# Graph convolutions on one core: slots released and arrivals relayed per eight blocks instead of four, TensorE and VectorE waiting once per four items

**Trace summary.** One profiled execution on the slowest core, in us unless ns is written; L12 is line 12 of the kernel. 1 busy time (PEld: TensorE's weight loads), 2 busy tenths in 40 slices (PEclk: granted clock), 3 DMA queues, 4 the chain that ended last, 5 costly groups with the idle time before them and its releaser, 6 DMA issues.

```text
span 5693.3 us, 62300 instructions
## 1 busy us (share of the span) xinstructions
PE 3780.1 (66%) x13751; PEld 2790.0 (49%) x13751; DVE 2196.3 (39%) x6067; ACT 1944.9 (34%) x4712; POOL 2843.6 (50%) x2838
## 2 busy tenths in 40 slices
PE   3655556777697899999355555555655555555669
PEld 2333335565587688888233333333433333333458
DVE  6443345565465411111333333333433333332741
ACT  6333332222354322222333333333433333333532
POOL 2666665565400133333466666666266666666013
PEclk6776778899896999999666666676866667666769
DMA  3333336666697244444533333333233333333212
GB/s 102 108 108 107 107 109 186 198 209 196 199 299 229 87 111 111 111 111 102 149 90 91 92 90 91 91 90 90 83 92 90 90 92 91 91 90 92 73 55 33
DMA packets 322754, 660.31 MB, mean 116 GB/s; under 512 B 60683, under 2 KB 143051, under 8 KB 322278
## 3 DMA queue, kind: packets, MB, share of 16 engines
q0 software_dynamic: 148960, 365.25, 22.4%
q1 hardware_dynamic: 173446, 291.08, 16.9%
HBM read 488.94 MB, written 175.00 MB: 117 GB/s over the span
## 4 chain that ended last, share of the span: by engine, by line
PE 21%; issue 13%; another core or an unknown queue 6%; DVE 6%; ACT 2%; DVEq 2%; DMA 1%; SPq 0%; POOL 0%; POOLq 0%; ACTq 0%
PE bank L1947 16%; DVE reg_b L1465 4%; PE bank L1893 2%; PE bank L1905 1%; PE bank L1865 1%; ACT reg_a L847 1%; DVEq L330 1%; ACT reg_a L857 1%; DVEq L1465 1%; DVE small L918 1%; DVEq L1463 0%; DMA conv_rows<-work 0%; PE bank L1928 0%; PE bank L1855 0%
## 5 line engine op out<-in xcount | busy, mean ns | idle before, releaser
L1947 PE MATMUL bank<-work,reg_a 128*128 x3520 | 1345.0, 534 | 1148.1 <-issue 899.3
L698 POOL DMA_INDIRECT work<-conv_rows,tables x1662 | 1571.5, 946 | 965.7 <-issue 490.0
L1947 PEld LDWEIGHTS bank<-work,reg_a 128*128 128x128 f32 x3520 | 852.3, 263 | 1640.9 <-issue 1513.4
L1465 DVE TENSOR_TENSOR reg_b<-reg_b,bank 128x257 f32 x1760 | 745.2, 423 | 1663.4 <-remote 580.3
L658 POOL DMA_INDIRECT messages<-work,small x880 | 894.6, 1017 | 558.0 <-ACT work L768 265.6
L1804 PE MATMUL bank<-reg_b,reg_a 128*128 x1760 | 602.4, 481 | 490.4 <-issue 287.6
L857 ACT ACTIVATE reg_a<-reg_a,ones 128x512 f32<-128x512 f32 x440 | 316.1, 718 | 1503.9 <-remote 729.9
L768 ACT ACTIVATE work<-bank,tables 128x256 f32<-128x256 f32 x880 | 399.3, 474 | 1010.7 <-PE bank L1804 574.0
L1804 PEld LDWEIGHTS bank<-reg_b,reg_a 128*128 128x128 f32 x1760 | 369.0, 233 | 696.4 <-issue 654.2
L847 ACT ACTIVATE reg_a<-iota,tables 128x128 f32<-128x128 f32 x1760 | 562.6, 391 | 46.7 <-DVEq L1603 13.1
L669 POOL DMA_INDIRECT work<-expert_in_rows,slot_t x112 | 111.6, 997 | 685.0 <-DVEq L1376 393.3
(11 more groups left out here) (386 smaller groups left out, 3951.6 us busy)
## 6 DMA issues: line engine op xcount, KB each, us to landing
reg_b<-messages SPq DMA_DIRECT2D x290, 258.0 KB
reg_a<-in_L_ffn_W_dram SPq DMA_DIRECT2D x56, 1024.0 KB, 4.9
work<-messages SPq DMA_DIRECT2D x128, 258.0 KB, 3.6
reg_a<-item_rows SPq DMA_DIRECT2D x110, 256.0 KB
work<-conv_rows,tables POOLq DMA_INDIRECT x1662
b_rows<-messages SPq DMA_DIRECT2D x96, 258.0 KB
messages<-work,small POOLq DMA_INDIRECT x880
conv_rows<-work SPq DMA_DIRECT2D x14, 896.0 KB, 4.0
```

Source lines behind the costliest of these rows:

```text
L698: g.indirect_dma_start(GC[:, u, 0:D], None, table, bass.IndirectOffsetOnAxis(ap=BSRC[:, b_:b_ + 1], axis=0)).then_inc(z(f"conv_in{u // 4}" ...
L1465: v.tensor_tensor(acc, acc, ps[i % 8][:, 0:D + 1], ALU.add).then_inc(z("conv_add"), 1)
L1947: pe.matmul(ps[i % 8][:, 0:D + 1], OHP[:, i % OHR, :], GCf[:, bass.ds(offs[i % 4], D + 1)], start=True, stop=True).then_inc(z(f"{tag}_mm"), 1)
```

**Timings so far.**

| what | value |
|---|---|
| time, median of 3 runs | 5707.43 us (5701.0 to 5711.45) |
| the profiled execution's own time | 5694.91 us |
| its span | 5693.3 us |
| PE busy | 3780.1 us (66%) |
| DVE busy | 2196.3 us (39%) |
| ACT busy | 1944.9 us (34%) |
| POOL busy | 2843.6 us (50%) |
| L1947, product of an item (PE) | 3520 instructions, 1345.0 us, 534 ns each |
| L1465, addition of an item (DVE) | 1760 instructions, 745.2 us, 423 ns each |
| L698, gather of a block (POOL) | 1662 instructions, 1571.5 us, 946 ns each |

**Task.**

```python
def _gcn_conv(x, src, dst, W, b):          # used twice, W1 and W2
    deg_out = jnp.maximum(segment_sum(ones, src, N), 1.0)
    deg_in = jnp.maximum(segment_sum(ones, dst, N), 1.0)
    h = (x * (deg_out ** (-0.5))[:, None]) @ W
    m = jax.ops.segment_sum(h[src], dst, num_segments=N)
    return m * (deg_in ** (-0.5))[:, None] + b
...
x = x + weighted_segment_sum(_layernorm(x))    # stage 1
x = x + mixture_of_experts(_layernorm(x))      # stage 2
h = relu(_gcn_conv(_layernorm(x), ...)); x = x + layer_norm(_gcn_conv(h, ...))   # stage 3
x = x + ffn_of_chosen_rows(_layernorm(x))      # stage 4
```

**Modification.** SyncE's groups grow from four blocks to eight: six groups of slots become three, and AHEAD goes from three groups (12 blocks) to two (16 blocks). GpSimd waits for free slots once per eight gathers. TensorE waits for one-hot matrices and for free banks once per four items, in each case for what the last of the four needs. VectorE waits for four products before it adds the first of them.

```diff
-        AHEAD = 3
-        assert AHEAD < UC // 4
+        AHEAD = 2
+        assert AHEAD < UC // 8 and UC % 8 == 0
...
             def arrived(tag, k):
 
-                sp.wait_ge(z(f"conv_in{k % (UC // 4)}"), gathered(tag, k))
-                sp.sem_inc(z(f"{tag}_landed"), min(4, NBLK - 4 * k))
+                sp.wait_ge(z(f"conv_in{k % (UC // 8)}"), gathered(tag, k))
+                sp.sem_inc(z(f"{tag}_landed"), min(8, NBLK - 8 * k))
 
             def relays(tag):
 
                 for k in range(AHEAD):
                     arrived(tag, k)
-                for k in range(NB4 - AHEAD):
-                    if k < NB4 - UC // 4:
-                        sp.wait_ge(z(f"{tag}_mm"), sp.value_load(ROW_L[:, k:k + 1], min_val=1, max_val=NI))
-                        sp.sem_inc(z(f"{tag}_free"), 4)
+                for k in range(NBC - AHEAD):
+                    if k < NBC - UC // 8:
+                        sp.wait_ge(z(f"{tag}_mm"), sp.value_load(ROW_L[:, 2 * k + 1:2 * k + 2], min_val=1, max_val=NI))
+                        sp.sem_inc(z(f"{tag}_free"), 8)
                     arrived(tag, k + AHEAD)
...
-                    if b_ >= UC and b_ % 4 == 0:
-                        pool.wait_ge(z(f"{tag}_free"), b_ - UC + 4)
+                    if b_ >= UC and b_ % 8 == 0:
+                        pool.wait_ge(z(f"{tag}_free"), b_ - UC + 8)
                     g.indirect_dma_start(GC[:, u, 0:D], None, table,
                                          bass.IndirectOffsetOnAxis(ap=BSRC[:, b_:b_ + 1], axis=0)
-                                         ).then_inc(z(f"conv_in{u // 4}"), 16)
+                                         ).then_inc(z(f"conv_in{u // 8}"), 16)
...
-                    v.wait_ge(z(f"{tag}_mm"), i + 1)
+                    if i % 4 == 0:
+                        v.wait_ge(z(f"{tag}_mm"), i + 4)
...
-                    pe.wait_ge(z("conv_oh"), CONV[tag] * NI + i + 1)
-                    if i >= 8:
-                        pe.wait_ge(z("conv_add"), CONV[tag] * NI + i - 7)
+                    if i % 4 == 0:
+                        pe.wait_ge(z("conv_oh"), CONV[tag] * NI + i + 4)
+                        if i >= 8:
+                            pe.wait_ge(z("conv_add"), CONV[tag] * NI + i - 4)
```

More of the change, by code:

```diff
@@ L74, in gnn_program @@
     NB4 = -(-NBLK // 4)
+    NBC = -(-NBLK // 8)
     assert UM % 8 == 0 and UC % 4 == 0 and NI % 8 == 0
@@ L430, in gnn_program @@
         CONV = dict(p1=0, p2=1)
-        AHEAD = 3
-        assert AHEAD < UC // 4
+        AHEAD = 2
+        assert AHEAD < UC // 8 and UC % 8 == 0
         def gathered(tag, g):
-            each = [16 * min(4, NBLK - 4 * k) for k in range(NB4)]
-            return CONV[tag] * sum(each[g % (UC // 4)::UC // 4]) + sum(each[g % (UC // 4):g + 1:UC // 4])
+            each = [16 * min(8, NBLK - 8 * k) for k in range(NBC)]
+            return CONV[tag] * sum(each[g % (UC // 8)::UC // 8]) + sum(each[g % (UC // 8):g + 1:UC // 8])
         def expert(engine, j):
```

**Effect.** Change in run time: +0.31%.

The changed kernel took 5725.55 us (median of 15 runs, 5705.18 to 5738.80) against 5707.43 us for the kernel before, a ratio of 1.0031 with a 95% interval of 1.0019 to 1.0042: slower by 18 us. In a later session, beside the kernel before again, it was 1.0039 (1.0022 to 1.0055). The direction of the prediction held and the time lies in its range, near the lower end, but the rise of 230 us that it gave as the likeliest was thirteen times too large.

A forecast was written before the change was run, and what follows sets the result against it. GpSimd was taken to bound both convolutions through gathers and late slot release; between 156 us more (longer stops) and some 500 us more (latency-bound loop), 230 us more was likeliest, giving 5940 us, range 5700 to 6220.

The forecast's parts named there:

- the rise of 230 us: Whole kernel: likeliest case, set between 156 us and some 500 us more, nearer the first; gives 5940 us.
- The waits taken from TensorE and VectorE lie off the path: Convolutions: TensorE and VectorE drain blocks about twice as fast as they are gathered, so their waits don't set the time.
- A group of eight is free 2.7 us later, so about 90 waits of 5.6 us replace 121 of 2.9 us, 156 us more: GpSimd's slot waits: a group is free only when its last item is done; sum 504 us instead of 348.
- If the loop is bound by latency, 16 blocks take 27.8 us instead of 22.8, some 500 us more: Gather and release loop: if latency alone bounds it, 5 us more of issue inside it adds some 500 us.
- 1.25 us a block, 1039 us if no slot is missing: GpSimd's gathers: 0.95 us each plus 0.30 us to the next, over 831 blocks, before 348 us of slot waits.
- The other side: Software queue drains steadily, slot waits mirror its backlog, lighter waits save a little: about 5695 us; faster by over 0.2%, 0.13.

The follow-up runs named there:

- slots always free: The kernel before, with SyncE releasing slots without waiting for products and TensorE multiplying by a fixed piece of another table: 6619.60 us, ratio 1.1691.

**Why the prediction was right in direction and wrong in size.**

**Main cause of the measured outcome.** Since the change, TensorE waits for the last of four banks before it starts the first of four items, and SyncE releases slots only for eight blocks at a time. Together these two can put the product that a release waits for behind a bundle that TensorE has not been allowed to start, and such a stop of GpSimd lasts about 7 us instead of 5. With TensorE's waits put back to once per item, and all else of the change kept, the kernel took 5668.4 us against 5686.6 us for the changed one on the same chip: the ratio to the kernel before fell from 1.0039 to 1.0008, the sum of GpSimd's stops from 339.2 to 329.8 us, and its stops over 6 us from three to none. Groups of eight alone measured 0.9972 and the bundled waits alone 0.9988, on another chip, so neither half made the kernel slower by itself.

The long stop can be read in the timeline of the changed kernel from 2946 us:

```profile
2946.09 2.09 DVE L1467 TENSOR_TENSOR reg_b<-reg_b,bank 128x257 f32 x4 [11.02 <-remote]
...
2948.42 1.22 PE L1950 MATMUL bank<-work,reg_a 128*128 x2 [9.71 <-DVE reg_b L1467]
...
2950.07 0.95 POOL L699 DMA_INDIRECT work<-conv_rows,tables  x1 [7.09 <-SPq L581]
```

All eight banks hold products that were started by 2938.4, and the release needs the ninth. VectorE sees the first of the eight at 2946.09 and adds four (2.09 us); only then does TensorE start the ninth, which ends at 2949.64; SyncE's release follows at 2949.68 and GpSimd at 2950.07, after 7.09 us. The same case in the kernel with TensorE's waits once per item:

```profile
3117.47 2.09 DVE L1467 TENSOR_TENSOR reg_b<-reg_b,bank 128x257 f32 x4 [10.58 <-remote]
...
3118.14 1.22 PE L1949 MATMUL bank<-work,reg_a 128*128 x2 [7.79 <-DVE reg_b L1467]
...
3119.66 0.94 POOL L699 DMA_INDIRECT work<-conv_rows,tables  x1 [4.97 <-SPq L581]
```

TensorE starts 0.67 us after VectorE instead of 2.33 us, since one addition is enough, and GpSimd's stop is 2.1 us shorter. In an ordinary stop of the changed kernel, 3.31 us long, the release waits for a product that is long done. Stops over 6 us stand in the traces of the changed kernel alone, five and three of them.

They do not make up the whole rise. First to last gather grew by 9.5 us over both convolutions in either session, and the tails behind the last gathers by 8.2 and 5.5 us, which makes up the 17.6 and 15.0 us by which the convolutions are longer. About 5 us of it is the gathers' own time, 1662 times 3 ns, which shows wherever VectorE's waits are bundled, and part of the tails does too: they were 36.7 us with TensorE's waits put back and 39.9 us with the bundled waits alone, against 33.0 and 34.6 us before.

**"The waits taken from TensorE and VectorE lie off the path": wrong in a way that mattered.** Taking them away gains nearly nothing (0.9988 alone), as said. But the waits were not only taken away, they were made stricter, and that puts them on the path when they meet the coarse release. TensorE was also said to wait most likely for arrivals; in the kernel before, from 3000 to 3600 us, arrivals ended 21.2 us of its idle time and free banks 30.2 us, and for most of it the profile names nothing.

**"A group of eight is free 2.7 us later, so about 90 waits of 5.6 us replace 121 of 2.9 us, 156 us more": wrong.** This is the step that failed, and the length of a stop is the term: 5.6 us were forecast and 3.4 us measured. There are 108 stops with 363.2 us in all instead of 121 with 348.0 us, 15 us more; in the last session the sum rose by only 3 us, from 336.3 to 339.2. With groups of eight alone there were 100 stops of 3.6 us, and the kernel was not slower (0.9972). The prediction took a stop to last until TensorE has worked off what is left of a group. Most stops are 2.5 to 3.7 us long in every kernel, and they last because the signal of a product that is already done is seen only when GpSimd has paused: in the stop at 3310 us of the changed kernel the products that it waited for had ended by about 3306.1, and their signals were seen at about 3313.4. That pause costs nearly the same whether four slots or eight hang on it. With 16 slots instead of 24 the stops stayed 12 or 16 gathers apart and the kernel measured 0.9968, where stops of 3 us in each 8 gathers, as fewer slots would bring if slots were the limit, would have made it about 290 us slower (an estimate).

So the direction and the range were met by luck. The coarser release, which the prediction priced at 156 to 500 us, cost nothing when it was alone; the 18 us come from its meeting with waits that the prediction had put at nothing.

**"If the loop is bound by latency, 16 blocks take 27.8 us instead of 22.8, some 500 us more": wrong.** Sixteen gathers took 23.3 us in the changed kernel and 23.2 us in the kernel before. The last landing seen comes 2.7 us after a group's last gather starts, so no gather's latency filled the 10 us of a group in flight. The 230 us given as likeliest stand between the two prices, of which neither came.

**"1.25 us a block, 1039 us if no slot is missing": wrong.** With slots always free the gathers started every 1.37 us on average, 1136 us from first to last, so only 68 of the 1204 us that the stage takes are to be had from stops at all, if that kernel, whose products read another table, can stand for this one.

**The other side, "the queue drains at a rate of its own and the waits only mirror it":** right that the sum of the stops hardly depends on how slots are handed back, wrong in that no data is queued; what is late is the sight of TensorE's signals.

**Shown and not shown.** Shown is that products are seen late while gathers run and promptly when they don't: with slots always free, one addition per 5.6 us during the gathers and one per 0.80 us after them, and 957 us more in all. Through what part of the chip a gather holds up these signals is not shown, and that the products themselves are not late rests on the starts of the products behind them, since the ends are modelled. TensorE's waits for banks and for one-hot matrices were put back together; that the banks are the costly ones is read from its idle time alone, of which free banks ended 693 us in the changed kernel (148 us before) and one-hot matrices 134 us (53 us before). Groups of eight with TensorE's waits bundled and VectorE's per item were not run. The two halves were timed on one chip and the whole in other sessions, and of the 18 us between the changed kernel and the one with TensorE's waits put back the traces show 9.6 us in the convolutions. Also open is why groups of eight alone came out 0.28% faster, and whether VectorE's bundled wait beside them costs anything: 1.0008 lies within 0.2% of the kernel before, and the two were measured in different sessions.

**What to carry to other kernels.**

Don't read a stop by the semaphore that ends it alone: look when the work behind the signal was done. If it was done long before, the wait is for the signal, and the group size changes little (348 us of stops with groups of four, 359 us with groups of eight alone). Bundling waits to the last of a group is not free where another engine releases resources on a product inside that group; test the halves of such a change each by itself and together, since here two harmless halves made a slower whole. And a wait that looks like waste can be what keeps an engine from starving others: without the 336 us of GpSimd's stops the kernel was 957 us slower.

**What the runs showed of the hardware that was not expected.**

- A stream of indirect gathers without pause holds back the signals of TensorE's products: 125 items in 700 us with gathers running, 664 in 530 us without. In the kernel before, with a stop of about 3 us in each 12 to 16 gathers, they get through.
- In the kernels that pause, queue instructions of TensorE, mostly under 0.25 us, often last about 0.70 us: 702 of them in the convolutions of the kernel before, register loads left out. Moving four items' waits to one place takes them to 5 with groups of eight and to 7 without, and saves no time (0.9988). They do not go with the late signals: in the kernel whose gathers never pause, where the signals are latest, only one lasts over 0.6 us. What makes them long is open.
- The 0.30 us between two gathers have room for other work of GpSimd: a memset between each two gathers left their pitch at 1.25 us.
- The granted clock of TensorE rose from 0.68 to 0.73 in the stretch 2800 to 4000 us with the change, and the median product instruction fell from 592 to 403 ns, without any gain, as TensorE is not what the stage waits for. With slots always free it stood at 0.50, its lower level of 1.2 GHz, through the gathers, with TensorE idle between single products, and at 0.97, near 2.4 GHz, behind them.
